# Root weights of the second half of the tokens spread by a broadcast read from DRAM in place of selector products, with new instruction orders

## The chip, the cores and the metric

The kernel runs on the eight cores of one Trainium2 chip. Each core has five engines that run side by side and meet only at semaphores: TensorE (PE, matrix products into the eight banks of PSUM), VectorE (DVE), ScalarE (ACT, activation functions, each from a table that is loaded when the next function lies in another one), GpSimd (POOL) and SyncE (SP, which here only issues DMAs). Every core works on one sequence of its own, 512 tokens of 128 channels, with the same weights and without a word to the others. The metric is the device time of the slowest core in microseconds (us).

## The reference, cut to what matters

There are two layers. Each adds to `x` the product of an attention-like branch and a gate; the gate is a mixture of experts.

```python
xn = _layernorm(x)                       # layer 0
s = attention(xn)                        # 16 heads of 8, softmax over 512 tokens
g = silu(moe0(xn))                       # 2 loops: rmsnorm, router, 8 experts, z = z + mixed
x = x + s * g
xn = _layernorm(x)                       # layer 1
s = holographic(xn)                      # running sums over tokens, phases, layernorm, gelu MLP
g = silu(moe1(xn))                       # below
x = x + s * g

# moe1: two of eight experts per token
p = sigmoid(xf @ router_w.T);  top_w, sel = top_k(p, 2);  top_w = top_w / top_w.sum()
h = einsum('td,edw->etw', xf, W1e)
y = einsum('etw,ewd->etd', square(relu(h)), W2e)
out = einsum('etd,te->td', y, cw)        # cw[t, sel] = top_w
```

Since a weight is not negative, `cw * square(relu(h))` is `square(sqrt(cw) * relu(h))`. The kernel multiplies by the root of the combine weight ("gain") and then squares, so each token's eight roots are needed on all 128 partitions, where the hidden units of an expert lie.

## The kernel before, in words

All orders are written out by hand: four tables name the steps of PE, ACT, DVE and POOL in the order in which each engine issues them (`PE_ORDER` also gives each step its PSUM bank after the `@`), and semaphores keep the data right. An engine never passes a step that waits, so a step's place in its table decides what is queued behind it.

Layer 0: `u.l.c` are the first products of expert chunk c in loop l (three products of 128x512 each, lines 392 to 396), `silu` (L712) their activation, `y.l.e` the second products (L504), `wy` and `add` (ACT L727, POOL L861) the weighted sum into `z` for six experts, `share` (DVE) for two. Between the loops stands a chain: the last `share`, `ssq` on DVE, `rms` on POOL, `zs` on DVE, the transposes `xs.1` on PE, `xT` on ACT, the split into a high and a low part on DVE, then `u.1.0`. Beside the experts run the `unit` steps (L520, scores of all heads for the row maxima that `max` on DVE, L1026, takes), from operands that SP stacks by 24 DMAs (L346) once ACT and DVE have made the high and the low part of the query and key projections (`cut`, L697 and L1071). `warm` and `tick` (L489, L492) are products of ones whose result nobody reads; they fill time on PE. Then comes attention: `s` (L559, scores of four heads and 128 keys), `exp` (ACT L753), `pv` (L568, values), `o` and `norm` (DVE L1106 to L1117), `att` (L576, output projection).

Layer 1 is worked in two halves of 256 tokens; the number after the dot is the half. For half h: `x1` (L1145 to L919) and `yn` (L1153) on DVE with `scale` on POOL between them, `yT` (PE, ACT), then the router (`lg1` and `sg`, `sigmoid` on POOL L883, `rank` and `cw2` on DVE, `root` on ACT L773), the phases (`q`, `phase`, `residue`, `turns`), the magnitudes (`mag`, `tg`, `acc`, `sqrt` on ACT L770, `recip` on DVE L1206), the running sums (`wgt`, `wc`, `scan` L1201), the rotation (`rot_a` on DVE L1210, `rot` on POOL L888, `rot_b`, `mem` L1218), and the MLP over the four context parts (`hida`, `hidb` L649, `st` L639, `var`, `ga` L1232, `gelu`, `gT` L658, `mlpa` L663 and L666, `mlp` L673, `out` L1238 and L1240). Half h of the second mixture: `f.h.n` (six products, L603 to L605, experts 2n and 2n+1), `gain.h.n` (DVE L1141: relu times the roots in `shares`), `square.h.n` (ACT L792), `y2.h.n` (L631), `mix`.

`shares` (128 x 2048) is one buffer for both halves. For half 0 (`BY_DMA`) PE transposes the roots (`rT`, L378), ACT copies them into `root_t` (L779), and SP writes these 8 KB to DRAM (L360), waits, and reads them back 128 times, 1 MB (L364). For half 1 DVE splits the roots into a high and a low part (`rr`, L1127 and L1128), PE transposes both, ACT copies (L782), and for each pair n two selector products (`bc.1.n`, L620) spread one row over all partitions, which ACT copies from PSUM into `shares` (L788). The selector is made by POOL once (`choose`, L864).

Of the kernel before, what the change touches and what calls it, by code (L numbers as in the profile page):

```python
# [67 lines left out]


PE_ORDER = """  # L70
    warm.0@2 warm.1@7 warm.2@1 warm.3@0 warm.4@4 zT@7 xs.0@2 qk.0@4 lg.0@1 u.0.0@6 u.0.1@7 qk.1@3 u.0.2@0 u.0.3@6
    y.0.0@2 y.0.1@1 u.0.4@5 u.0.5@2 u.0.6@4 u.0.7@7 u.0.8@5 u.0.9@2 y.0.2@1 unit.0@4 unit.1@2 u.0.10@6 u.0.11@7
    y.0.3@0 y.0.4@6 unit.2@4 y.0.5@7 unit.3@0 unit.4@2 u.0.12@5 u.0.13@4 u.0.14@7 u.0.15@5 unit.5@2 unit.6@0 y.0.6@4
    unit.7@2 y.0.7@7 tick.0@0 unit.8@2 unit.9@4 unit.10@6 tick.1@1 tick.2@1 v@0 xs.1@2 rows@3 unit.11@0 lg.1@2
    u.1.0@3 u.1.1@4 u.1.2@5 u.1.3@6 u.1.4@4 unit.12@2 unit.13@0 u.1.5@6 y.1.0@5 u.1.6@7 y.1.1@4 unit.14@6 unit.15@2
    u.1.7@5 u.1.8@1 y.1.2@4 unit.16@0 unit.17@2 u.1.9@5 y.1.3@6 mpt.0@4 unit.18@0 unit.19@2 y.1.4@7 unit.20@4
    unit.21@0 u.1.10@6 u.1.11@2 u.1.12@3 u.1.13@6 unit.22@0 unit.23@4 u.1.14@2 u.1.15@3 unit.24@0 unit.25@6 y.1.5@2
    unit.26@4 s.0@0 y.1.6@3 unit.27@6 s.1@4 y.1.7@2 s.2@0 unit.28@4 s.3@6 pv.0@3 pv.1 s.4@0 s.5@4 unit.29@6 pv.2
    pv.3 unit.30@0 s.6@6 unit.31@4 pv.4@2 cols@3 s.7@6 s.8@0 pv.5 pv.6 s.9@6 pv.7 mpt.1@0 s.10@4 pv.8@3 s.11@6
    s.12@0 s.13@4 pv.9 pv.10 pv.11 s.14@6 pv.12@1 pv.13 s.15@4 s.16@6 s.17@2 pv.14 pv.15 s.18@4 att.0@0 s.19@6  # L80
    s.20@2 s.21@4 pv.16@1 pv.17 pv.18 pv.19 pv.20@6 yT.0@3 s.22@0 s.23@4 lg1.0@2 q.0@7 s.24@0 pv.21 s.25@2 pv.22
    s.26@0 pv.23 mag.0@2 s.27@4 pv.24@6 s.28@0 s.29@2 pv.25 pv.26 s.30@4 s.31@0 pv.27 pv.28@7 pv.29 pv.30 pv.31
    rT.0@0 att.1@7 f.0.0@6 f.0.1@7 f.0.2@0 f.0.3@5 yT.1@2 lg1.1@1 mag.1@3 q.1@2 f.1.0@3 f.1.1@1 f.1.2@6 y2.0.0@7
    y2.0.1 y2.0.2 y2.0.3 rT.1@0 bc.1.0@2 bc.1.1@0 hida.0@4 bc.1.2@3 bc.1.3@0 f.1.3@2 y2.1.0@3 y2.1.1 hidb.0 st.0@6
    hida.1@0 y2.1.2 hidb.1 st.1@6 y2.1.3 mlpa.0@7 mlpa.1@6 gT.0@5 gT.1@4 mlp.0 mlp.1
"""

ACT_ORDER = """
    w1hi.0 nT xT.0 silu.0.0 tanh.0 silu.0.1 w1hi.1 silu.0.2 silu.0.3 wy.0.0 cut.0 cut.1 wy.0.1 silu.0.4 silu.0.5
    silu.0.6 silu.0.7 v_hi silu.0.8 silu.0.9 silu.0.10 silu.0.11 wy.0.2 wy.0.3 wy.0.4 wy.0.5 silu.0.12 silu.0.13  # L90
    silu.0.14 silu.0.15 sin xT.1 rows silu.1.0 silu.1.1 silu.1.2 silu.1.3 tanh.1 silu.1.4 silu.1.5 wy.1.0 silu.1.6
    wy.1.1 silu.1.7 silu.1.8 wy.1.2 silu.1.9 wy.1.3 wy.1.4 silu.1.10 silu.1.11 silu.1.12 silu.1.13 silu.1.14
    silu.1.15 wy.1.5 exp.0 exp.1 exp.2 exp.3 exp.4 exp.5 exp.6 gate.0 exp.7 exp.8 exp.9 exp.10 exp.11 exp.12 exp.13
    exp.14 exp.15 exp.16 exp.17 exp.18 exp.19 exp.20 exp.21 yT.0 exp.22 exp.23 exp.24 exp.25 exp.26 tg.0 exp.27
    exp.28 exp.29 exp.30 exp.31 root.0 rT.0 sqrt.0 turns.0 yT.1 tg.1 square.0.0 square.0.1 sqrt.1 square.0.2
    square.0.3 root.1 rT.1 bc.1.0 bc.1.1 square.1.0 square.1.1 bc.1.2 bc.1.3 turns.1 squares.0 mix.0 square.1.2
    squares.1 square.1.3 gelu.0 mix.1 gelu.1 gT.0 gT.1
"""

DVE_ORDER = """  # L100
    w1lo.0 split0.0 route_a.0 route_b.0 w1lo.1 cut.0 cut.1 trig max.0 max.1 max.2 max.3 max.4 max.5 max.6 share.0.6
    max.7 share.0.7 ssq max.8 zs v max.9 split0.1 max.10 max.11 route_a.1 route_b.1 max.12 max.13 max.14 max.15
    neg.0 v_lo max.16 max.17 mpt.0 max.18 max.19 max.20 max.21 max.22 max.23 max.24 max.25 max.26 max.27 share.1.6
    max.28 share.1.7 max.29 o.0 max.30 max.31 neg.1 w1g mpt.1 o.1 gate.0 norm.0 norm.1 o.2 norm.2 o.3 norm.3 x1.0
    yn.0 o.4 norm.4 sg.0 phase.0 split.0 residue.0 o.5 rank.0 wgt.0 wc.0 cw2.0 o.6 norm.5 norm.6 o.7 acc.0 norm.7
    scan.0 x1.1 rot_a.0 yn.1 recip.0 sg.1 split.1 acc.1 gain.0.0 gain.0.1 gain.0.2 gain.0.3 rank.1 cw2.1 rr.1
    phase.1 residue.1 gain.1.0 gain.1.1 rot_b.0 mem.0 wgt.1 wc.1 scan.1 gain.1.2 recip.1 rot_a.1 rot_b.1 mem.1 mix.0
    gain.1.3 var.0 var.1 ga.0 ga.1 mix.1 out.0 out.1
"""
# [1201 lines left out]
```

## Time and profile before

| | |
|---|---|
| device time, 3 runs | median 162.94 us (159.68 to 163.74) |
| profiled execution, device time | 160.07 us |
| its span, slowest core | 158.3 us (all cores 156.9 to 158.3) |
| busy: PE, DVE, ACT, POOL | 146.2, 124.2, 99.6, 53.3 us |
| chain that ended last, by engine | PE 71%, DVE 9%, ACT 5%, DMA 4%, issue 3%, POOL 3% |
| mean granted TensorE clock | 1.000 on seven cores, 0.986 on core 3 |

The span runs from the first to the last instruction; 1.8 us of the device time lie around it. The rows below are of the slowest core, core 6, where nothing else is said. A matmul's end is modelled, so a busy PE is a PE with work in it, not one at its peak. In a timeline a bracket gives the idle time ahead of an instruction and what ended it. The trace names some buffers by the tensor that shares their place (`hid` for phases, `x` for `x1`, `w_sb` for the MLP's `ga` and `gT`, `v_sb` for `v2`).

### The profile page before, as it was taken

The page shows a single profiled execution, that of the slowest core. Times are in us where ns is not written, and L with a number is a line of the kernel's source. Part 1 is how long each engine was busy: PE and PEld are TensorE (multiplying, and loading weights), DVE is VectorE, ACT ScalarE, POOL GpSimd, SP SyncE. Part 2 cuts the span into 40 slices and gives each one's busy share as a digit, 9 for nine tenths or more (in the row PEclk, how much of TensorE's full clock was granted, in tenths as well). Part 3 has the DMA queues.
Part 4 walks back from the last instruction along what each step waited for, and adds up shares of the span by engine and source line. Part 5 has one row for each costly group of instructions (what it writes and reads, how often), then busy time and mean ns, then how long its engine had stood idle before and what let it go on. Part 6 is the DMA issues. An engine that isn't in the chain of part 4 may idle for free.

```text
span 158.3 us, 3094 instructions; the slowest of 8 cores (156.9 to 158.3 us)
## 1 busy us (share of the span) xinstructions
PE 146.2 (92%) x1126; PEld 107.7 (68%) x1126; DVE 124.2 (78%) x315; ACT 99.6 (63%) x176; POOL 53.3 (34%) x60
## 2 busy tenths in 40 slices
...
GB/s 134 195 285 315 318 106 68 103 108 55 4 0 0 0 0 4 0 17 0 2 4 0 4 10 8 4 0 0 4 2 72 195 4 0 2 0 4 0 0 66
DMA packets 3729, 8.29 MB, mean 52 GB/s; under 512 B 633, under 2 KB 1922, under 8 KB 3330
## 3 DMA queue, kind: packets, MB, share of 16 engines
...
q8 instruction: 9, 0.15, 0.4%
...
## 4 chain that ended last, share of the span: by engine, by line
PE 71%; DVE 9%; ACT 5%; DMA 4%; issue 3%; POOL 3%; SPq 2%; DVEq 0%; POOLq 0%
PE ps L504 17%; PE ps L568 7%; PE ps L559 6%; PE ps L520 5%; PE ps L392 5%; PE ps L649 5%; PE ps L396 4%; PE ps L393 4%; PE ps L576 2%; PE ps L631 2%; DMA x_in_sb<-in_x 2%; DMA q_st<-squares 2%; SPq L346 2%; PE ps L492 2%; DVE fr L1141 2%
## 5 line engine op out<-in xcount | busy, mean ns | idle before, releaser
L1026 DVE TENSOR_REDUCE smax<-ps 128x2 f32<-128x1024 f32 x32 | 37.8, 1217 | 8.1 <-PE ps L520 7.8
L753 ACT ACTIVATE probs<-ps 128x1024 f32<-128x1024 f32 x32 | 30.7, 1025 | 3.8 <-PE ps L559 3.7
L504 PEld LDWEIGHTS ps<-w_sb,hid 128*128 128x128 f32 x256 | 30.1, 192 | 2.4 <-issue 1.6
L504 PE MATMUL ps<-w_sb,hid 128*128 128x128 f32 x256 | 31.6, 278 | 0.0
L712 ACT ACTIVATE hid<-ps 128x512 f32<-128x512 f32 x32 | 18.7, 606 | 10.3 <-PE ps L396 9.2
L861 POOL TENSOR_TENSOR z<-z,part_y 128x512 f32<-128x512 f32 x12 | 15.3, 1278 | 23.3 <-ACT part_y L727 23.1
L727 ACT ACTIVATE part_y<-ps,cw 128x128 f32<-128x128 f32 x48 | 13.8, 374 | 11.1 <-PE ps L504 9.2
L568 PE MATMUL ps<-probs,v_aug 128*32 128x256 f32 x256 | 17.8, 386 | 0.2 <-ACT probs L753 0.2
L392 PE MATMUL ps<-x_hi,w_hi 128*128 128x512 f32 x32 | 14.1, 440 | 0.0
L559 PEld LDWEIGHTS ps<-q_st,k_st 32*128 32x128 f32 x128 | 8.9, 183 | 6.7 <-ACT probs L753 3.3
L559 PE MATMUL ps<-q_st,k_st 32*128 32x256 f32 x128 | 13.0, 311 | 0.4 <-DVE o_sb L1106 0.2
L396 PE MATMUL ps<-x_lo,w_hi 128*128 128x512 f32 x32 | 12.7, 397 | 0.0
L393 PE MATMUL ps<-x_hi,w_lo 128*128 128x512 f32 x32 | 12.5, 392 | 0.0
L820 POOL TENSOR_SCALAR rstd_d<-mv 128x2 f32<-128x2 f32 x2 | 0.5, 232 | 35.1 <-DVE mv L919 35.1
L520 PE MATMUL ps<-k_st,q_st 32*128 32x512 f32 x64 | 10.7, 489 | 1.1 <-DMA q_st<-squares 1.1
L568 PEld LDWEIGHTS ps<-probs,v_aug 128*32 128x32 f32 x256 | 6.3, 108 | 6.4 <-ACT probs L753 2.1
L631 PE MATMUL ps<-v_sb,fr 128*128 128x128 f32 x64 | 8.1, 278 | 0.7 <-ACT fr L792 0.7
L631 PEld LDWEIGHTS ps<-v_sb,fr 128*128 128x128 f32 x64 | 7.6, 192 | 0.9 <-ACT fr L792 0.9
L520 PEld LDWEIGHTS ps<-k_st,q_st 32*128 32x128 f32 x64 | 4.3, 181 | 5.5 <-issue 3.3
L392 PEld LDWEIGHTS ps<-x_hi,w_hi 128*128 128x128 f32 x32 | 6.0, 188 | 2.8 <-issue 2.0
L649 PE MATMUL ps<-w1g,work 128*128 128x257 f32 x32 | 7.8, 386 | 0.0
L489 PE MATMUL ps<-ones_row 128*128 128x512 f32 x10 | 6.4, 801 | 1.4 <-DVE ones_row L997 1.4
...
## 6 DMA issues: line engine op xcount, KB each, us to landing
...
w_sb<-in_w SPq DMA_DIRECT2D x1, 1024.0 KB, 12.6
shares<-scr_r SPq DMA_DIRECT2D x1, 1024.0 KB, 6.0
...
```

Of the source, the lines that this page charges most:

```text
L392: e.matmul(u, hi[:, cols], m_hi, start=True, stop=False)
L393: e.matmul(u, lo[:, cols], m_hi, start=False, stop=False)
L396: e.matmul(u, hi[:, cols], m_lo, start=False, stop=True).then_inc(done, 1)
L504: i = e.matmul(bank[:, t * P:(t + 1) * P], hid[:, m % RING, t * P:(t + 1) * P], w2_sb[:, m, :], start=c == 0, stop=c == 1)
L520: i = e.matmul(pair[:, k, :], q_st[rows_, j, t * P:(t + 1) * P], k_st[rows_, j, :], start=True, stop=True)
L559: i = e.matmul(pair[:, g % 2, j % 2 * HS:(j % 2 + 1) * HS], k_st[rows_, j, kt * P:(kt + 1) * P], q_st[rows_, j, span(h)], start=True, stop ...
L568: i = e.matmul(bank[32 * a:32 * a + 32, 0:HS], v_aug[:, kt * H + HJ * g + j, :], probs[:, v % PROBS, a, :], start=kt == 0, stop=kt == NT - ...
L631: i = e.matmul(bank[:, t * P:(t + 1) * P], fr[:, n, k * HS + t * P:k * HS + (t + 1) * P], v2_sb[:, 2 * n + k, :], start=n == k == t == 0, ...
L649: i = e.matmul(pair[:, t % HT, 0:G1 + 1], ctxt[:, c, t * P:(t + 1) * P], w1g[:, c, :], start=c == 0, stop=c == CTX - 1)
L712: a(hid[:, c % RING, :], bank_of("u", loop, c), ACT.Silu).then_inc(w.h_ok, 1)
L753: a(probs[:, v % PROBS].rearrange("p (u c) n -> p u (c n)", u=2), pair_of("s", v), ACT.Exp, scale=float(HD) ** -0.5).then_inc(w.p_ok, 1)
L1026: e.tensor_reduce(smax[:, t, at_:at_ + HJ + 1:HJ], pair_of("unit", n), AX.X, ALU.max).then_inc(w.max_ok, 1)
```

## The change

`BY_DMA` becomes `(0, 1)`. The code for this path was there, so nothing else in it is edited: for half 1, too, the roots are transposed as they are (8 rows in place of 16), copied into `root_t` once the first write to DRAM is done, written, and read back into `shares` once all four gains of half 0 are done. `rr.1`, the four `bc.1.n` steps on PE and on ACT, and `choose` are gone. All four tables are replaced.

```diff
-BY_DMA = (0,)
+BY_DMA = (0, 1)
 PE_ORDER = """
-    warm.0@2 warm.1@7 warm.2@1 warm.3@0 warm.4@4 zT@7 xs.0@2 qk.0@4 lg.0@1 u.0.0@6 u.0.1@7 qk.1@3 u.0.2@0 u.0.3@6
-    y.0.0@2 y.0.1@1 u.0.4@5 u.0.5@2 u.0.6@4 u.0.7@7 u.0.8@5 u.0.9@2 y.0.2@1 unit.0@4 unit.1@2 u.0.10@6 u.0.11@7
-    unit.7@2 y.0.7@7 tick.0@0 unit.8@2 unit.9@4 unit.10@6 tick.1@1 tick.2@1 v@0 xs.1@2 rows@3 unit.11@0 lg.1@2
...
+    warm.0@0 warm.1@0 warm.2@7 warm.3@7 zT@0 xs.0@6 qk.0@3 lg.0@5 u.0.0@7 u.0.1@4 u.0.2@6 u.0.3@7 qk.1@0 y.0.0@6
+    y.0.1@1 u.0.4@3 u.0.5@6 u.0.6@2 u.0.7@0 y.0.2@5 u.0.8@4 u.0.9@2 u.0.10@3 u.0.11@0 unit.0@6 unit.1@4 unit.2@2
+    unit.8@0 y.0.6@3 y.0.7@2 unit.9@4 unit.10@0 tick.0@7 warm.4@7 rows@6 tick.1@3 xs.1@5 tick.2@6 lg.1@7 u.1.0@1
...
 ACT_ORDER = """
-    w1hi.0 nT xT.0 silu.0.0 tanh.0 silu.0.1 w1hi.1 silu.0.2 silu.0.3 wy.0.0 cut.0 cut.1 wy.0.1 silu.0.4 silu.0.5
+    w1hi.0 nT xT.0 tanh.0 silu.0.0 silu.0.1 silu.0.2 w1hi.1 cut.0 silu.0.3 cut.1 wy.0.0 wy.0.1 silu.0.4 silu.0.5
...
-    square.0.3 root.1 rT.1 bc.1.0 bc.1.1 square.1.0 square.1.1 bc.1.2 bc.1.3 turns.1 squares.0 mix.0 square.1.2
+    exp.29 exp.30 exp.31 sqrt.0 root.0 rT.0 turns.0 yT.1 tg.1 turns.1 square.0.0 root.1 rT.1 square.0.1 sqrt.1
...
```

The first place is VectorE just ahead of and behind the start of layer 1's second half (`x1.1`, L1145). Before, the two running sums of half 0 stand ahead of it and the first rotation of half 0 (L1210, L1211) fills the wait for POOL behind it:

```order
L1201 SCALAR_TENSOR_TENSOR scan<-ones_row,wc 128x256
L1201 SCALAR_TENSOR_TENSOR scan<-ones_row,ws 128x256
L1145 SCALAR_TENSOR_TENSOR x<-ps,gate 128x256
L1147 TENSOR_TENSOR x<-x,x_in_sb 128x256
L916 BN_STATS bn<-x 128x6 x2
L919 BN_AGGR mv<-bn 128x2 x2
L1210 TENSOR_TENSOR hid<-scan,hid 128x256
L1211 TENSOR_TENSOR hid<-scan,hid 128x256
L1153 TENSOR_SCALAR yn<-x,mv,rstd_d 128x128 x2
```

The same place now, with the split of half 0 (L925, L927) ahead and the weighting of half 0 (`wc.0`, L1197 and L1198) in the wait:

```order
L925 CAST y_hi<-yT 128x256
L927 TENSOR_TENSOR y_lo<-yT,y_hi 128x256
L1145 SCALAR_TENSOR_TENSOR x<-ps,gate 128x256
L1147 TENSOR_TENSOR x<-x,x_in_sb 128x256
L916 BN_STATS bn<-x 128x6 x2
L919 BN_AGGR mv<-bn 128x2 x2
L1197 TENSOR_TENSOR wc<-hid,cos_phi 128x256
L1198 TENSOR_TENSOR ws<-hid,sin_phi 128x256
L1153 TENSOR_SCALAR yn<-x,mv,rstd_d 128x128 x2
```

So half 0's sums and first rotation have moved behind `x1.1`. The second place is VectorE from the gains to the second half's rotation. Before, where L1210 and what follows are already half 1's:

```order
L1141 SCALAR_TENSOR_TENSOR fr<-ps,shares 128x512 x2
L1214 TENSOR_TENSOR mem<-wc,hid 128x256
L1215 TENSOR_TENSOR mem<-hid,ws 128x256
L1218 SCALAR_TENSOR_TENSOR work<-mem,inv 128x256 x2
L1195 SCALAR_TENSOR_TENSOR hid<-hid,yT 128x256
L1197 TENSOR_TENSOR wc<-hid,cos_phi 128x256
L1198 TENSOR_TENSOR ws<-hid,sin_phi 128x256
L1201 SCALAR_TENSOR_TENSOR scan<-ones_row,scan,wc 128x256
L1201 SCALAR_TENSOR_TENSOR scan<-ones_row,scan,ws 128x256
L1141 SCALAR_TENSOR_TENSOR fr<-ps,shares 128x512
L1206 RECIPROCAL inv<-inv 128x256
L1210 TENSOR_TENSOR hid<-scan,hid 128x256
```

Now, where the rows shown end with half 1's sums, ahead of all four gains of half 1 and `mix.0`:

```order
L1201 SCALAR_TENSOR_TENSOR scan<-ones_row,wc 128x256
L1201 SCALAR_TENSOR_TENSOR scan<-ones_row,ws 128x256
L1206 RECIPROCAL inv<-inv 128x256
L1210 TENSOR_TENSOR hid<-scan,hid 128x256
L1211 TENSOR_TENSOR hid<-scan,hid 128x256
L1214 TENSOR_TENSOR mem<-wc,hid 128x256
L1215 TENSOR_TENSOR mem<-hid,ws 128x256
L1218 SCALAR_TENSOR_TENSOR work<-mem,inv 128x256 x2
L1197 TENSOR_TENSOR wc<-hid,cos_phi 128x256
L1198 TENSOR_TENSOR ws<-hid,sin_phi 128x256
L1201 SCALAR_TENSOR_TENSOR scan<-ones_row,scan,wc 128x256
L1201 SCALAR_TENSOR_TENSOR scan<-ones_row,scan,ws 128x256
```

Two gains of half 1 that stood ahead of the rotation of half 0 now follow the sums of half 1, and all four stand ahead of half 1's rotation. The third place is TensorE where the selector products (L620) stood, from the second products of half 0 (L631) on. Before:

```order
L631 MATMUL ps<-v_sb,fr 128x128 x16
L378 MATMUL ps<-c_first,root_r 16x128 x2
L620 MATMUL ps<-w_hi,w_lo 128x256 x4
L649 MATMUL ps<-w1g,work 128x257 x4
L620 MATMUL ps<-w_hi,w_lo 128x256 x4
L603 MATMUL ps<-y_hi,v_hi 128x256
```

Now the transposes of the roots (L378) stand ahead of the second products of half 0, behind the first of half 1's first products (L603 to L605) and `hida.0` (L649):

```order
L649 MATMUL ps<-w1g,work 128x257 x4
L603 MATMUL ps<-y_hi,v_hi 128x256
L604 MATMUL ps<-y_hi,v_lo 128x256
L605 MATMUL ps<-y_lo,v_hi 128x256
L603 MATMUL ps<-y_hi,v_hi 128x256
L604 MATMUL ps<-y_hi,v_lo 128x256
L605 MATMUL ps<-y_lo,v_hi 128x256
L378 MATMUL ps<-c_first,root 8x128 x2
L631 MATMUL ps<-v_sb,fr 128x128 x16
```

Everything behind L378 on TensorE now waits for `root.1`; three of half 1's four first products have moved behind L631.

## Rows read from the trace of the kernel before

**Rows 1.** Busy time by stretch: span, PE, PEld, DVE, ACT, POOL, PEclk, DMA share, GB/s.

```profile
8.38:26.75 18.37, 16.52 (x100) 13.38 (x100) 15.49 (x43) 11.97 (x25) 7.85 (x10) 1.00 0.71 225
26.75:82.25 55.50, 55.48 (x372) 43.78 (x372) 46.28 (x86) 29.89 (x70) 24.38 (x24) 1.00 0.09 23
82.25:116.80 34.55, 33.75 (x414) 18.39 (x414) 26.50 (x82) 30.73 (x34) 5.17 (x5) 1.00 0.01 4
116.80:120.02 3.22, 2.24 (x24) 2.21 (x21) 3.05 (x9) 2.63 (x6) 0.00 (x0) 1.00 0.01 3
120.02:145.79 25.77, 22.76 (x157) 19.93 (x156) 23.87 (x61) 16.99 (x30) 8.13 (x9) 1.00 0.11 42
145.79:156.02 10.23, 9.08 (x61) 7.50 (x60) 5.75 (x20) 5.33 (x11) 1.78 (x4) 1.00 0.00 0
```

**Rows 2.** Timeline, TensorE: the first unit step and its wait.

```profile
26.75 0.63 PE L520 MATMUL ps<-k_st,q_st 32*128 32x512 f32 x4 [1.11 <-DMA q_st<-squares]
```

**Rows 3.** Chain that ended last in order of time, between the loops: start, us, what.

```profile
43.15 0.86 PE ps L492 x2
...
44.97 1.91 PE ps L492 x4
46.88 0.89 PE ps L511 x8
...
50.26 0.33 PE ps L392
```

**Rows 4.** Timeline around the start of the second half, three engines.

```profile
116.90 0.45 DVE L1106 STREAM_TRANSPOSE o_sb<-ps 128x256 f32<-128x256 f32 x1
...
117.81 0.38 PE L378 MATMUL ps<-c_first,root 128*8 128x128 f32 x2 [0.98 <-ACT root L773]
...
118.23 0.36 ACT L779 COPY root_t<-ps 8x256 f32<-8x256 f32 x1 [0.56 <-PE ps L378]
...
119.25 0.66 DVE L1201 TENSOR_TENSOR_SCAN scan<-ones_row,ws 128x256 f32<-128x256 f32 x1
...
119.89 0.35 SPq L364 DMA_DIRECT2D shares<-scr_r  x1
...
120.02 0.42 DVE L1145 SCALAR_TENSOR_TENSOR x<-ps,gate 128x256 f32<-128x256 f32 x1
```

**Rows 5.** Issues by line: KB each, us from issue to landing.

```profile
shares<-scr_r SPq DMA_DIRECT2D x1, 1024.0 KB, 6.0
```

**Rows 6.** Timeline, VectorE in the second half.

```profile
121.93 0.42 DVE L1211 TENSOR_TENSOR hid<-scan,hid 128x256 f32<-128x256 f32 x1
...
123.79 1.75 DVE L1206 RECIPROCAL inv<-inv 128x256 f32<-128x256 f32 x1
...
127.06 2.46 DVE L1141 SCALAR_TENSOR_TENSOR fr<-ps,shares 128x512 f32<-128x512 f32 x4
...
129.44 0.70 DVE L1180 TENSOR_SCALAR sp<-sp 128x16 f32<-128x16 f32 x1
...
133.23 0.17 DVE L1127 CAST root_r<-root 128x16 fp32r<-128x16 f32 x1 [0.28 <-ACT root L773]
...
145.71 0.41 DVE L1123 SCALAR_TENSOR_TENSOR mix<-mixt,ps 128x256 f32<-128x256 f32 x1
```

**Rows 7.** Timeline: selector products, and their copies on ScalarE.

```profile
134.64 0.70 PE L620 MATMUL ps<-w_hi,w_lo 16*128 16x256 f32 x4 [0.50 <-issue]
...
135.14 1.07 ACT L788 COPY shares<-ps 128x512 f32<-128x512 f32 x2 [0.60 <-PE ps L620]
```

**Rows 8.** Busy time by stretch on core 3, columns as above.

```profile
120.00:125.00 5.00, 3.87 (x27) 3.44 (x28) 4.20 (x14) 2.22 (x4) 1.75 (x3) 1.00 0.63 210
125.00:130.00 5.00, 4.71 (x26) 4.34 (x25) 4.89 (x11) 3.56 (x7) 4.29 (x3) 0.66 0.02 3
```

**Rows 9.** Timeline, the end: TensorE's last transposes and the last VectorE instruction.

```profile
151.78 1.04 PE L658 MATMUL ps<-c_first,w_sb 128*128 128x128 f32 x8
...
155.60 0.42 DVE L1240 TENSOR_TENSOR zs<-zs,x 128x256 f32<-128x256 f32 x1
```

More of the change, by code:

```diff
@@ L76 @@
[L76 to L85, printed above, removed]
+    warm.0@0 warm.1@0 warm.2@7 warm.3@7 zT@0 xs.0@6 qk.0@3 lg.0@5 u.0.0@7 u.0.1@4 u.0.2@6 u.0.3@7 qk.1@0 y.0.0@6
@@ new lines @@
+    u.1.11@3 mpt.0@1 unit.21@4 unit.22@6 u.1.12@2 u.1.13@1 unit.23@4 unit.24@2 y.1.5@0 u.1.14@4 u.1.15@1 unit.25@6
+    unit.26@4 y.1.6@3 s.0@0 unit.27@6 s.1@4 y.1.7@2 s.2@6 s.3@0 pv.0@3 unit.28@4 pv.1 unit.29@6 pv.2 pv.3 s.4@0
+    unit.30@4 s.5@2 s.6@6 cols@0 s.7@4 s.8@2 pv.4@1 unit.31@6 pv.5 s.9@4 pv.6 pv.7 mpt.1@2 s.10@4 s.11@2 s.12@0
+    pv.8@7 pv.9 pv.10 s.13@4 s.14@2 pv.11 pv.12@6 s.15@0 pv.13 s.16@2 pv.14 pv.15 s.17@0 s.18@4 s.19@2 att.0@7
+    pv.16@0 s.20@4 s.21@2 s.22@6 pv.17 pv.18 pv.19 s.23@4 s.24@2 yT.0@1 pv.20@0 lg1.0@1 q.0@6 mag.0@1 pv.21 s.25@6
@@ L86 @@
+    s.26@4 pv.22 pv.23 s.27@2 s.28@6 pv.24@1 pv.25 s.29@2 s.30@4 pv.26 pv.27 s.31@6 pv.28@0 pv.29 pv.30 pv.31
+    att.1@2 rT.0@7 f.0.0@3 f.0.1@7 f.0.2@0 yT.1@1 lg1.1@1 q.1@6 mag.1@1 f.0.3@2 hida.0@4 f.1.0@6 rT.1@1 y2.0.0@3
+    y2.0.1 y2.0.2 y2.0.3 f.1.1@2 hida.1@0 f.1.2@7 hidb.0 f.1.3@6 y2.1.0@2 mlpa.0@7 st.0@3 y2.1.1 hidb.1 st.1@3
+    y2.1.2 y2.1.3 mlpa.1@4 gT.0@0 gT.1@3 mlp.0 mlp.1
 """
 ACT_ORDER = """
-    w1hi.0 nT xT.0 silu.0.0 tanh.0 silu.0.1 w1hi.1 silu.0.2 silu.0.3 wy.0.0 cut.0 cut.1 wy.0.1 silu.0.4 silu.0.5
@@ L90 @@
[L90 to L94, printed above, removed]
```

34 lines of the change are left out of this document (20 added, 14 removed).

## The prediction

> **What bounds the kernel now.** I read the stretches first: one row each for the stretches into which the program falls, with borders at the first product, the first unit step, the end of `y.1.7`, the end of `pv.31`, the start of `x1.1`, the end of `mem.1` and the last VectorE instruction [rows 1]. From 8.38 to 82.25 TensorE sets the pace: 16.52 of 18.37 us and then 55.48 of 55.50 us are filled, and the one larger hole behind the opening waits is the 1.11 us that the first unit step waits for its stacked operands [rows 2]. From 82.25 to 116.80 TensorE (33.75 of 34.55) and ScalarE (30.73, nearly all of it the 30 exponentials of this stretch) are both close to full. From there on it turns: between 116.80 and 145.79 VectorE is busy for 3.05 of 3.22 and 23.87 of 25.77 us, TensorE for less, and in the last 10.23 us a chain of short steps runs from engine to engine. The chain that ended last gives TensorE 71% over the whole span; that share is an average over stretches with different limits, so I price each edit in its own stretch.
>
> **The sum's own time.** The profiled execution took 160.07 us, 158.3 of them its span. The three runs shown have a median of 162.94 and reach from 159.68 to 163.74, so the profiled one lies 2.87 below the median. The sum is made against 160.07.
>
> **What is removed.** Eight selector products on TensorE (four in 0.70 [rows 7], so about 1.4 in all), four copies on ScalarE (two in 1.07, so 2.1), the selector on POOL, and `rr.1` on VectorE, 0.28 of waiting and two operations of 0.17, together about 0.6 [rows 6]. All of it lies in the stretch from 120.02 to 145.79, except the selector, which lies in POOL's idle time. There VectorE sets the pace, so only its 0.6 counts; the products and copies are worth nothing as long as VectorE ends later than they do, and 1.4 if TensorE did.
>
> **What is added.** One more trip through DRAM. For half 0 it took from the end of the copy at 118.59 to the landing 6.0 after the issue at 119.89, thus 7.3 us [rows 4, 5]. I take the same for half 1, where no other large transfer is on its way. Whether that is hidden is worked out below.
>
> **The new orders, stretch by stretch.**
>
> *Up to the end of y.1.7.* `cut.0` and `cut.1` now stand ahead of `wy.0.0` on ScalarE, and two more `u` steps stand ahead of `unit.0` on TensorE. Operands come earlier and the wait comes later, so I count its 1.11 as gone. Against that, the chain between the loops stays as long as it was: from the end of `y.0.7` at 43.15 to `u.1.0` at 50.26 [rows 3]. Before, it covered four units, `v` and `rows`, and three products of ones (0.86 and 1.91). Now it covers two units, `rows` and four products of ones. Two units (three took 0.96 between 44.01 and 44.97, so 0.64) and `v` (0.89) have to be done where TensorE is full. 1.53 - 1.11 = +0.4. Bounds: -0.5 (the chain gets shorter by what it no longer covers, at most about 0.9) and +1.5 (the wait stays).
>
> *Up to the end of pv.31.* The same steps in another mix. ScalarE idles once more (`gate.0` two exponentials earlier, `s.4` behind `pv.3`) and once less (three `s` steps ahead of `att.0`). I take 0, with bounds of -0.8 (all of TensorE's idle time [rows 1]) and +1.0 (one exponential later).
>
> *Up to x1.1.* Before, `att.1` stood behind the transposes of `root.0`, which waited 0.98, and VectorE did `acc.0` and the two sums of half 0 ahead of `x1.1`, until 119.91 [rows 4]. Now `att.1` goes first and VectorE has `o.7` (0.45), `norm.7` (0.9) and `split.0` (0.75) left, once `norm.6` is done, 0.35 behind `pv.31`. So `x1.1` comes 2.45 behind `pv.31` in place of 3.22: -0.75. Bounds: -1.3 (VectorE free at `pv.31`, only `o.7`, `norm.7` and the last part of `att.1`) and 0.
>
> *From x1.1 to mem.1.* What moved out from ahead of `x1.1` comes back here, in VectorE's fullest stretch: two sums of 0.66 or a little more (1.35), and two rotation operations of 0.42 (0.8), since `wc.0` now takes the gap that they filled. The fourth gain of half 1 (2.46 / 4 = 0.62) and `mix.0` (0.41) moved from behind `mem.1` to ahead of it [rows 6]. 1.35 + 0.8 + 0.62 + 0.41 - 0.6 for `rr.1` = 2.6. Of that I take off 0.5: before, a tiny operation at 129.44 lasted 0.70, and it need not meet the same company again. +2.1. Bounds: +0.8 (TensorE, not VectorE, held `mem.1` for part of it) and +3.2 (nothing taken off).
>
> *From mem.1 to the end.* Before, all four transposes waited at 151.78 behind both `mlpa` steps, and `mlp.0` started with `mlp.1` still to come; the end was 10.23 behind `mem.1` [rows 1, 9]. Now `mlpa.0` and `st.0` are done by then and `mlp.0` runs while `gelu.1` ends. `var.0`, `ga.0`, `var.1`, `ga.1` with POOL in between take 5.0 in a row, then half a `gelu` 0.45, transposes 0.35, two copies 1.1, half of the second products 1.0 and `out.1` 0.9 with a few hundredths each: 9.1. -1.1. Bounds: -1.7 and +0.3 (TensorE late with `hidb.1`).
>
> Sum: +0.4 + 0 - 0.75 + 2.1 - 1.1 = +0.65, so 160.7 us.
>
> **Is the second broadcast hidden?** Adding VectorE's steps up from the start of `x1.1`: `cw2.1` ends at 13.1, `root.1` (behind `turns.1` and a table load) at 13.5, its copy at 14.3, and the data are there at 14.3 + 7.3 = 21.6. `gain.1.0` is VectorE's turn at 23.0. It is hidden with 1.4 to spare; SP passes it ahead of nothing but the output.
>
> **TensorE's wait for root.1.** TensorE is through with `f.1.0` about 9.6 behind `x1.1` and then stands at `rT.1` until 13.6. Nothing on the path waits there, but the granted clock may fall. Core 3 shows it: after five microseconds with 3.87 filled the clock was 0.66 in the next five, part of them at 1.2 GHz, and the core's span was no longer for it; core 6, with the same holes, stayed at 2.4 GHz [rows 1, 8]. By core 6 this costs nothing. By core 3 the products behind `rT.1` run at half speed for a while, 1.7 us of TensorE's time, of which VectorE hides all but about 0.3. The Trainium skill, "TensorE: Matmul & The Clock Gate", section "Why this matters for your kernels", asks that long idle gaps between bursts of products be avoided, since the clock goes back to half after them. By that rule this new order is the worse one, the wait being the longest of the program, and the sum would be 161.0.
>
> **Rivals.**
> 1. *TensorE sets the last 40 us after all* (faster). The chain that ended last speaks for it, with TensorE in most of its pieces there; 23.87 against 22.76 busy speaks against it. Then the moved VectorE work is hidden and 1.4 of products leave: 0.4 - 0.75 - 1.4 - 1.1 = -2.85, 157.2 us.
> 2. *The clock falls at the start* (slower). One of five warm-up products is gone there; the idle time ahead of `zT` grows by about a microsecond. If the clock then stands at 1.2 GHz as long as on core 3 (a third of 5 us missing, 1.7 us of TensorE's time [rows 8]), where TensorE is the bound behind it: 162.4 us.
> 3. *The second broadcast is late* (slower). It decides from 8.7 us on, in place of 7.3, and each microsecond beyond costs one, as all four gains of half 1 and `mem.1` stand behind it on VectorE. A transfer of 9 in place of 6.0 gives +1.6, 162.3; one of 12 gives 165.3. Against it: nothing else is on the queue then.
> 4. *The orders even out* and the path is as long as before: 160.1, inside the first case's range.
>
> **How the numbers follow.** Forecast (with rival 4) 0.52, its own range 159.4 to 162.0; rival 1 0.16; rival 2 0.17; rival 3 0.08; 0.07 for several bounds on one side. The time given is the forecast's, 160.7. The range goes from 158.4, inside rival 1, to 164.2: the bounds above with rivals 2 and 3, and the fact that the runs of one kernel spread over 4 us, with the sum made on one near their low end. A change of about 2%, 3.2 us, is what a measurement of this kernel can tell from no change. Below 156.9 lies only rival 1 with another bound on its side: 0.07. Above 163.3 lie a late broadcast of more than 10.5 us, or rival 2 with upper bounds: 0.15. The rest, 0.78, is within.
>
> **What would show it.** Right: no wait ahead of the first unit step; `x1.1` about 2.5 behind the end of `pv.31`; `mem.1` about 28 behind `x1.1` with VectorE full between; the second broadcast landed before `gain.1.0` starts; the end about 9 behind `mem.1`. Wrong: VectorE idle ahead of `gain.1.0`, a clock under 1.00 in the first 15 us, TensorE idle for long in the experts of loop 1, or `mem.1` no later behind `x1.1` than before.

## The result, and the profile after

The changed kernel took 165.69 us in the median of 6 runs (165.41 to 166.15), the kernel before 161.73 beside it: a ratio of 1.0351, 95% interval 1.0318 to 1.0383. It is slower by 3.5%, where 160.7 and no change that can be told were predicted, and the time lies above the range. Some executions of any kernel here are longer than its others because a few cores show a lower granted clock, and the ratios leave those out; of the changed kernel every execution has such cores (at least one with 0.958), so that this loss stands in its ratio.

Span and granted TensorE clock of each core, profiled execution after:

```profile
core 0: 163.7 us, clock 0.958
core 1: 159.7 us, clock 0.989
...
core 3: 160.7 us, clock 0.979
core 4: 159.4 us, clock 0.989
core 5: 162.5 us, clock 0.968
core 6: 162.1 us, clock 0.968
core 7: 159.6 us, clock 0.989
```

Two losses lie on top of each other: all cores are longer than before (156.9 to 158.3), cores 1, 2, 4 and 7 by 1.4 to 3.0 us, and cores 0, 3, 5 and 6 lose up to 4 more. Busy time by stretch, with the borders of [rows 1]: all six of core 1, and the first of core 0.

```profile
8.47:28.37 19.90, 17.87 (x104) 14.46 (x104) 16.29 (x43) 14.15 (x31) 6.36 (x8) 1.00 0.67 215
28.37:82.50 54.13, 54.13 (x369) 42.07 (x368) 45.68 (x85) 26.58 (x66) 24.03 (x25) 1.00 0.06 17
82.50:117.27 34.77, 34.18 (x416) 19.03 (x415) 25.61 (x77) 31.15 (x35) 5.30 (x5) 1.00 0.01 4
117.27:119.72 2.45, 2.29 (x20) 2.02 (x19) 2.14 (x8) 1.22 (x3) 0.00 (x0) 1.00 0.00 0
119.72:147.10 27.38, 22.78 (x145) 19.81 (x144) 25.76 (x66) 16.95 (x29) 8.65 (x9) 0.94 0.20 78
147.10:157.46 10.36, 9.20 (x68) 8.10 (x66) 4.79 (x18) 4.70 (x10) 1.77 (x4) 1.00 0.01 2
```

```profile
8.40:32.36 23.96, 21.93 (x104) 17.68 (x105) 17.24 (x43) 14.15 (x30) 6.55 (x8) 0.79 0.58 181
```

From the second stretch on the two cores agree within 0.1 us. The whole difference between them, and most of the loss, is in the opening, which the prediction took as unchanged. Timelines of core 0 there, of VectorE, GpSimd and TensorE:

```profile
8.74 2.17 DVE L1014 TENSOR_SCALAR zs<-z,rms_n 128x128 f32<-128x128 f32 x4 [0.49 <-POOL rms_n L821]
```

```profile
7.62 1.01 POOL L821 TENSOR_TENSOR rms_n<-rms_n,minus_half 128x4 f32<-128x4 f32 x1
8.58 1.80 POOL L835 MEMSET v_aug<- 128x2048 f32 x1
```

```profile
8.40 0.63 PE L378 MATMUL ps<-c_first,z 128*128 128x128 f32 x4 [0.59 <-DVE z L1009]
11.06 1.09 PE L537 MATMUL ps<-c_first,zs 128*128 128x128 f32 x4 [2.03 <-DVE zs L1014]
11.94 1.92 PE L478 MATMUL ps<-nT,c_first 128*128 128x512 f32 x2
```

The four operations of `zs` by themselves (least, median and largest time of one in ns, then when the first and the last started), on this core and on core 6 before:

```profile
L1014 DVE TENSOR_SCALAR zs<-z,rms_n x4: 274/944/1721, 8.7 to 10.6; 128x128 f32<-128x128 f32 x4
```

```profile
L1014 DVE TENSOR_SCALAR zs<-z,rms_n x4: 279/280/285, 8.7 to 9.3; 128x128 f32<-128x128 f32 x4
```

`v_aug` is now the first word of GpSimd's table. Its fill starts the moment `rms_n` is done, and so does VectorE's `zs`, which needs `rms_n`; `zs` takes 2.17 us, where it took 0.87 before, and one of its four operations 1.72 us, where none took 0.29. TensorE, done with `zT`, stands empty for 2.03 us, and `xs.0` starts at 11.06, where it started at 9.75. Behind the hole core 0's products run at half speed (`xs.0` 1.09 in place of 0.63, the two of L478 1.92 in place of 1.02). Busy time by stretch on core 0, then on core 1, which had the same hole:

```profile
10.00:15.00 5.00, 3.94 (x13) 2.89 (x14) 2.63 (x7) 0.69 (x1) 0.61 (x2) 0.53 0.96 312
15.00:20.00 5.00, 5.00 (x13) 3.99 (x14) 4.08 (x24) 2.00 (x5) 0.00 (x0) 0.50 0.83 306
```

```profile
10.00:15.00 5.00, 3.87 (x21) 2.90 (x22) 3.93 (x16) 1.20 (x3) 0.68 (x2) 1.00 0.95 300
15.00:20.00 5.00, 5.00 (x35) 4.27 (x34) 4.55 (x18) 4.91 (x11) 0.00 (x0) 1.00 0.80 301
```

Core 0 has gone to the lower level, 1.2 GHz, for some 10 us; core 1 has stayed at 2.4. The stretches as the start of `xs.0` and then lengths (first and last rows of the timelines, borders as above), last column the end of the last VectorE instruction:

| kernel, core | xs.0 | to y.1.7 | to pv.31 | to x1.1 | to mem.1 | to the end | end |
|---|---|---|---|---|---|---|---|
| before, 6 | 9.75 | 72.50 | 34.55 | 3.22 | 25.77 | 10.23 | 156.02 |
| after, 1 | 11.13 | 71.37 | 34.77 | 2.45 | 27.38 | 10.36 | 157.46 |
| after, 0 | 11.06 | 75.44 | 34.67 | 2.50 | 27.39 | 10.35 | 161.41 |

Core 0 after against core 6 before: +1.31, +2.94, +0.12, -0.72, +1.62, +0.12, together 5.39, which is the difference of the two spans (163.7 - 158.3).

### The profile page after: what moved, and what is told of

It is laid out like the page before. It is cut to its first block and busy times, and to the rows that moved or that the text cites. A ratio compares the mean times of both kernels' runs of the same rounds, so it can differ in the third digit from the quotient of the medians.

```text
span 163.7 us, 3067 instructions; the slowest of 8 cores (159.4 to 163.7 us)
## 1 busy us (share of the span) xinstructions
PE 150.9 (92%) x1118; PEld 111.1 (68%) x1118; DVE 124.5 (76%) x313; ACT 96.8 (59%) x172; POOL 52.1 (32%) x59
## 5 line engine op out<-in xcount | busy, mean ns | idle before, releaser
L392 PE MATMUL ps<-x_hi,w_hi 128*128 128x512 f32 x32 | 14.8, 462 | 0.0
L396 PE MATMUL ps<-x_lo,w_hi 128*128 128x512 f32 x32 | 13.5, 423 | 0.0
L393 PE MATMUL ps<-x_hi,w_lo 128*128 128x512 f32 x32 | 13.5, 421 | 0.0
L520 PE MATMUL ps<-k_st,q_st 32*128 32x512 f32 x64 | 9.3, 489 | 0.0
L489 PE MATMUL ps<-ones_row 128*128 128x512 f32 x10 | 7.4, 896 | 1.4 <-DVE ones_row L997 1.4
L649 PE MATMUL ps<-w1g,work 128*128 128x257 f32 x32 | 8.4, 408 | 0.0
L631 PE MATMUL ps<-v_sb,fr 128*128 128x128 f32 x64 | 8.3, 281 | 0.0
L392 PEld LDWEIGHTS ps<-x_hi,w_hi 128*128 128x128 f32 x32 | 6.6, 207 | 1.7 <-issue 0.7
L631 PEld LDWEIGHTS ps<-v_sb,fr 128*128 128x128 f32 x64 | 7.6, 191 | 0.3 <-ACT fr L792 0.2
L396 PEld LDWEIGHTS ps<-x_lo,w_hi 128*128 128x128 f32 x32 | 6.6, 205 | 1.6
```

Source lines behind the costliest of these rows:

```text
L392: e.matmul(u, hi[:, cols], m_hi, start=True, stop=False)
L393: e.matmul(u, lo[:, cols], m_hi, start=False, stop=False)
L396: e.matmul(u, hi[:, cols], m_lo, start=False, stop=True).then_inc(done, 1)
L631: i = e.matmul(bank[:, t * P:(t + 1) * P], fr[:, n, k * HS + t * P:k * HS + (t + 1) * P], v2_sb[:, 2 * n + k, :], start=n == k == t == 0, ...
```

## The experiments

Four series, each on one chip and beside the kernel before: the four kernels of the start; both edits, the broadcast alone and the two splices; the filled hole and the tail; the last kernel. Stretches compared between two series, or with the profile after, can come from different chips. Where no ratio is given, the lowest time of each is.

**The start: fill or warm-up?** Theory A blames the place of `v_aug`; theory B, my rival 2, the warm-up step that is missing ahead of `zT`. Four kernels set them apart.

```diff
@@ POOL_ORDER of after
-v_aug add.0.0 add.0.1
+add.0.0 v_aug add.0.1
```

> The changed kernel with one edit: on GpSimd the step v_aug (L835, a 1.80 us fill, and L837) stands behind add.0.0 and no longer first. Theory A (the fill, running from 8.64 us, holds VectorE's four zs scalings at 2.17 instead of 0.87 us, makes the first products of TensorE 1.35 us late and opens the 2.03 us hole behind which its clock falls on four cores): zs takes about 0.87 us again, xs.0 starts at about 9.8 us, the granted clock is 1.00 on all cores in the first 20 us, and the time falls by 1.4 to 5 us from 165.7 to about 161 to 162.5. Theory B (the fifth warm-up product that is missing at the start lets the clock fall): zs and xs.0 as in A, but four or so cores still show 0.5 to 0.7 between 10 and 20 us, and the time falls by the 1.35 us alone, to about 164.3. Of the tail neither expects a change: the last VectorE instruction still stands about 10.4 us behind mem.1, and mem.1 about 27.3 us behind x1.1.

```diff
@@ PE_ORDER of after
-warm.3@7 zT@0
+warm.3@7 warm.4@7 zT@0
...
-tick.0@7 warm.4@7 rows@6
+tick.0@7 warm.5@7 rows@6
```

> The changed kernel with one edit: a fifth warm-up step of TensorE (two products) ahead of zT again, v_aug still first on GpSimd. Theory A (v_aug): zs still takes about 2.2 us, the hole ahead of xs.0 is still about 2.0 us, the clock still falls on several cores, and the time stays at 165 to 166 us. Theory B (the missing warm-up): the clock is 1.00 on all cores in the first 20 us, and the time falls to about 162 us, the late start of 1.35 us staying.

```diff
@@ POOL_ORDER of before
-fold.0 v_aug add.0.0
+v_aug fold.0 add.0.0
```

> The kernel before with one edit: v_aug stands first on GpSimd, ahead of fold.0. All five warm-up steps stand. Theory A: zs goes from 0.87 to about 2.2 us, xs.0 from 9.75 to about 11.1 us, and the clock falls on several cores between 10 and 20 us; the time rises by 1.4 to 5 us, so 163 to 166.5 against 161.7. Theory B: the late start of 1.35 us is there, but the clock stays at 1.00, so about 163.0 us. A third reading, that GpSimd's fill costs VectorE nothing, expects 161.7 us and xs.0 at 9.75 us.

```diff
@@ PE_ORDER of before
-warm.3@0 warm.4@4 zT@7
+warm.3@0 zT@7
```

> The kernel before with one edit: the fifth warm-up step of TensorE (two products) left out. Theory A: xs.0 stays at about 9.75 us and the clock at 1.00, so 161.7 us within 0.8. Theory B: the clock falls on several cores between 9 and 20 us, and the time rises by 2 to 4 us, to 163.7 to 165.7.

TensorE's `xs.0` in the two changed kernels: with the fill later (core 1), and with five warm-ups and the fill first (core 2).

```profile
9.50 0.63 PE L537 MATMUL ps<-c_first,zs 128*128 128x128 f32 x4 [0.73 <-DVE zs L1014]
```

```profile
10.93 0.68 PE L537 MATMUL ps<-c_first,zs 128*128 128x128 f32 x4 [2.03 <-DVE zs L1014]
```

With the fill later, `zs` is back at 0.87, the hole at 0.73, and seven cores keep 1.00 up to 20 us; the lowest of four times is 162.63 (the others 165.37 to 180.55), beside 160.29 of the kernel before. With the fifth warm-up alone the hole is still 2.03 (1.70 on core 6), three cores fall (core 2: 0.64 and 0.68 in the two stretches from 10 to 20), and the time stays at 165.42. In the kernel before, the fill put first makes `zs` 2.17 and the hole 2.03 on seven cores (1.61 on core 6), five cores fall, and the lowest time is 167.90; that is more than A allowed, as the clock fell there a second time (last section). One warm-up fewer leaves it at 160.50 and 161.08 in its two lowest executions, where the kernel before has 160.29 and 160.58 (the ratio on record, 0.9783, 0.9627 to 0.9939, is unclear). So A holds, and B as the cause falls. Nor does the idle time ahead of `zT` part the cores of the changed kernel: it was 0.24 to 1.31 on the four that fell and 0.79 to 1.16 on the others. Whether B has a small part isn't shown: with four warm-ups one core of eight still fell in either kernel, but so did one of the first splice below, which has five. In the changed kernel it was core 5, where a weight came late as well and TensorE waited 0.57 more:

```profile
8.32 0.63 PE L378 MATMUL ps<-c_first,z 128*128 128x128 f32 x4 [1.78 <-DVE z L1009]
9.68 0.63 PE L537 MATMUL ps<-c_first,zs 128*128 128x128 f32 x4 [0.74 <-DVE zs L1014]
10.88 1.88 PE L478 MATMUL ps<-nT,c_first 128*128 128x512 f32 x2 [0.57 <-ACT nT L694]
```

**Hole or lateness?** The changed kernel with products of ones in the hole, the fill still first:

```diff
@@ PE_ORDER of after
-zT@0 xs.0@6
+zT@0 warm.5@7 warm.6@7 xs.0@6
```

> The changed kernel (v_aug first on GpSimd, four warm-up steps) with one edit: two steps of products of ones on TensorE between zT and xs.0, where it stood empty for 2.03 us. It parts the two costs of the faulty start. If the hole is what lets the clock fall, zs still takes 2.17 us and xs.0 still starts at 11.1 us or a little later, but the granted clock is 1.00 from 10 to 20 us on all cores; every core ends like the changed kernel's undisturbed ones, the last VectorE instruction at 157 to 158 us, and the time is 161 to 162.5, about 1.5 to 2 us above the kernel before instead of 4 to 5. Rival (late operands or the transfers of the opening let the clock fall, not the hole): several cores still show 0.5 to 0.7 there, and the time stays at 164 to 166.

Timeline of TensorE, core 0:

```profile
8.82 1.88 PE L489 MATMUL ps<-ones_row 128*128 128x512 f32 x4
11.01 0.63 PE L537 MATMUL ps<-c_first,zs 128*128 128x128 f32 x4 [0.31 <-DVE zs L1014]
```

The start is as late as after, the hole 0.31, and all eight cores keep 1.00 from 10 to 15 us, with four warm-ups ahead of `zT` and 0.93 to 2.02 us of idling behind them, which speaks against B once more. The ratio to the kernel before is 1.0155 (1.0090 to 1.0220), against 1.0351: the low clock is worth the 2.0% between them, about 3.2 us (an estimate, as the two ratios come from two series), and the late start with the tail is what remains. The expected 161 to 162.5 was missed (164.89). On this chip all cores of the four kernels that were traced show 0.81 from 25 to 30 us and 0.82 to 0.89 from 20 to 40, and the kernel before, not traced there, is longer too (161.84 at its lowest); what sets this off wasn't tried.

**Both edits at the start.** The diffs of the first two kernels together:

> The changed kernel with both edits at the start: v_aug behind add.0.0 on GpSimd, and a fifth warm-up step ahead of zT. If the start alone made the loss (theory A with B as its helper), zs takes 0.87 us, xs.0 starts near 9.8 us, the clock is 1.00 from 5 to 20 us on at least seven cores, and the time is that of the kernel before within 1.3 us (sum of the other measured stretches: -0.5 up to y.1.7, +0.1, -0.7, +1.6, +0.1, together +0.6). If the new tail is dear too (rival: the long wait of TensorE at rT.1 lets the clock fall there and VectorE doesn't hide it), mem.1 stands 28 us or more behind x1.1 on the slowest core and the time stays 1.5 us or more above the kernel before.

No core falls before 120 us, but the time is 164.23 (ratio 1.0239, 1.0083 to 1.0394). On cores 0 to 5 the end took 12.67 in place of 10.36; the last stretches of core 0 and of core 6:

```profile
146.26:158.93 12.67, 11.60 (x71) 10.23 (x71) 5.07 (x17) 4.64 (x10) 1.77 (x4) 0.81 0.01 4
```

```profile
146.02:156.38 10.36, 9.20 (x68) 8.10 (x66) 4.79 (x18) 4.70 (x10) 1.77 (x4) 1.00 0.01 2
```

The granted clock is 0.81, which is neither level. The same tail has 10.3 to 10.4 in after and in the kernel with the fills below, so the tail alone doesn't make it; on this chip the second splice below, with the same tail, shows 12.67 on cores 0 to 3 and 10.33 on cores 4 to 7. What sets it off wasn't tried. The Trainium skill, "TensorE: Matmul & The Clock Gate", section "Seeing it yourself", tells of a limit on current that takes a whole die to 13/16 once three of its cores run products together. 13/16 is 0.81 and agrees with the row on the first die; on the second, though, only cores 4 and 5 show it, and no run here tests the rule.

**The broadcast in the old order, and the two ends spliced.** First `BY_DMA = (0, 1)` with the tables of before, only the dropped steps taken out:

> The kernel before with the second broadcast from DRAM alone: no selector products, copies, selector or rr.1, every other step in its old order. Theory (the new VectorE order is what hides the broadcast): the shares of half 1 land about 6 us behind the copy of root.1's transposes, so near 139 to 140 us on a core whose x1.1 starts at 119.3, while gain.1.0 has its turn near 134.5; VectorE waits there 3 to 5 us, mem.1 stands 28 to 30 us behind x1.1 in place of 25.8, and the time rises by 2.5 to 4. Rival (a transfer that is hidden anyway): no wait above 0.5, and the time falls by about 0.6, rr.1's share.

VectorE and TensorE on core 1 (lines stand two earlier in this file):

```profile
141.18 1.29 DVE L1139 SCALAR_TENSOR_TENSOR fr<-ps,shares 128x512 f32<-128x512 f32 x2 [6.24 <-DMA shares<-scr_r]
```

```profile
142.68 3.75 PE L629 MATMUL ps<-v_sb,fr 128*128 128x128 f32 x16 [6.73 <-ACT fr L790]
```

VectorE waits 6.24, more than expected, and TensorE 6.73. `mem.1` comes 30.0 to 31.8 behind `x1.1`, the ratio is 1.0461 (1.0225 to 1.0696). The broadcast is issued at nearly the same time in both kernels (135.22 here, 135.36 in after), but VectorE's turn for `gain.1.0` comes at 134.94 here and at 142.03 in after: it is hidden there only because the new order gives VectorE other work.

Then the orders of after up to `pv.31`, with both edits at the start, joined to the tail of before:

> The other splice: the changed orders up to the same border, with v_aug behind add.0.0 and five warm-up steps at the start, and from there on the orders of the kernel before with its selector products. It prices the changed front without its faulty start. By stretches of the changed kernel: from xs.0 to the end of y.1.7 about 71.4 us in place of 71.4 to 72.5, 34.7 up to the end of pv.31 in place of 34.6, and 3.2, 25.8 and 10.2 behind it as before; so -0.5 us on the kernel before, within what can be told apart from nothing. By my prediction of the front (two units and v on the path, the wait for the stacked operands gone) it would be +0.4.

160.37 us, ratio 0.9985 (0.9936 to 1.0035). Behind `pv.31` `x1.1` comes 3.64 (the join costs 0.42), 25.76 and 10.22 follow. In the profiled execution core 4 fell at the start all the same (0.86 and 0.80 in the stretches from 10 to 20), behind a hole of 0.61 and a wait of 1.05 for `nT`. So the new front without its faulty start costs nothing.

The opposite join, the old front with the new tail, does not price the tail. It put `acc.0` where its operand from ScalarE comes late, VectorE waited 3.07 there and TensorE 2.85:

> A splice: all four orders of the kernel before up to pv.31, exp.31 and norm.4 (and add.1.5 on GpSimd), from there on those of the changed kernel with the second broadcast. It prices the changed tail alone. By the changed kernel's stretches on its undisturbed cores: x1.1 about 2.45 behind the end of pv.31 in place of 3.19, mem.1 27.4 behind x1.1 in place of 25.8, the last VectorE instruction 10.35 behind mem.1 in place of 10.23, so +1.0 us on the kernel before. By my prediction of the tail it would be +0.25 (-0.75, +2.1, -1.1). If the changed tail makes the clock fall on the path, mem.1 comes 28 to 29 behind x1.1 and it is +2. The start is that of the kernel before: xs.0 near 9.75, clock 1.00 up to 20 us.

```profile
113.17 1.08 PE L566 MATMUL ps<-probs,v_aug 128*32 128x256 f32 x8 [2.85 <-DVE o_sb L1104]
```

```profile
110.00:115.00 5.00, 2.15 (x20) 1.14 (x19) 4.19 (x13) 1.43 (x2) 0.00 (x0) 0.68 0.01 3
115.00:120.00 5.00, 5.00 (x44) 2.42 (x46) 2.19 (x10) 3.58 (x4) 0.00 (x0) 0.50 0.01 2
```

(Lines stand two earlier; then busy time by stretch, core 0.) What it shows is the hole again: behind it the clock fell on all eight cores, and the stretch up to `pv.31` took 38.9 to 43.3 in place of 34.6; 170.72 us.

**The tail.** Three kernels, all with both edits at the start: TensorE's holes filled; `gain.1.3` back behind `mem.1`; both.

```diff
@@ PE_ORDER
-f.0.2@0 yT.1@1
+f.0.2@0 warm.6@1 yT.1@1
-f.1.0@6 rT.1@1
+f.1.0@6 warm.7@1 warm.8@1 warm.9@1 rT.1@1
```

> The changed kernel with both edits at the start, and four steps of products of ones in the tail: one ahead of yT.1 (TensorE stood empty for 1.41 us there) and three ahead of rT.1 (2.20 us). Theory (the two holes let the clock fall, and what falls there reaches the path on some cores): the clock is 1.00 from 120 to 140 us, hida.0 takes 1.9 in place of 2.97 us, and mem.1 stands 27.4 us behind x1.1 on every core, in place of 27.4 to 28.8. Rival (VectorE hides the low clock): mem.1 moves by less than 0.3 on every core. In the earlier kernel with both edits the clock was 0.81 in the last 15 us on six cores, and the end took 12.67 in place of 10.35: if that comes from TensorE's being busier there, it is here too; if it was a matter of that run's chip, the end is 10.35.

```diff
@@ DVE_ORDER
-gain.1.2 gain.1.3 mix.0 rot_a.1 rot_b.1 mem.1 var.0
+gain.1.2 mix.0 rot_a.1 rot_b.1 mem.1 var.0 gain.1.3
@@ ACT_ORDER
-square.1.3 squares.1
+squares.1 square.1.3
```

> The changed kernel with both edits at the start, and gain.1.3 of VectorE moved back behind mem.1, into the wait that var.0 leaves while GpSimd works (mix.0 one place earlier; on ScalarE square.1.3 behind squares.1). It weighs the step of my prediction that failed, that work taken ahead of mem.1 comes back in the end stretch. If the end is a chain from mem.1 on, mem.1 stands 0.62 us earlier (26.75 behind x1.1 on an undisturbed core in place of 27.38), the end stays at about 10.4, and the kernel gains 0.6. If TensorE's work sets the end (from hidb.1 on it has no hole but 0.24 us), the end grows by 0.3 to 0.7 and the gain is 0 to 0.3.

> The edits of the two kernels above together: both edits at the start, four filling steps in the tail, gain.1.3 behind mem.1. If both theories hold, x1.1 comes 2.45 behind pv.31, mem.1 26.8 behind x1.1 and the end 10.4 behind it on every core, so about 0.3 less than the 39.2 us of the kernel before from pv.31 on, and with the front of -0.3 the time is that of the kernel before less 0.6 us: the same by any measurement, 160 to 161.5 us. If a low clock comes back in the tail, it is 162 to 164.

With the fills the clock is 1.00 from 120 to 140 us and `mem.1` stands 27.36 to 27.39 behind `x1.1` on all eight cores, where it was 27.4 to 28.7 with both start edits and no fills: the holes cost up to 1.3 us on some cores, none on others (at most 0.2 in the profile after, where it stands at 27.36 to 27.54). Ratio 1.0133 (1.0026 to 1.0241). `gain.1.3` behind `mem.1` wins 0.63 there and loses as much behind it. Busy time, from `mem.1` to the end, core 2, with the fills alone and with both edits:

```profile
147.37:157.73 10.36, 9.20 (x68) 8.10 (x66) 4.77 (x17) 4.69 (x10) 1.78 (x4) 1.00 0.00 0
```

```profile
147.11:158.09 10.98, 9.82 (x72) 8.72 (x72) 5.61 (x19) 5.24 (x11) 1.78 (x4) 1.00 0.00 0
```

Alone, without the fills, that edit gives 1.0209 (1.0101 to 1.0318); with them 1.0063 (1.0030 to 1.0097), an interval inside that of the fills alone, so the times don't show what it is worth.

**TensorE's row, or the chain over `var.1`?** One kernel more, on the last one:

```diff
@@ DVE_ORDER
-mem.0 wc.1
+mem.0 mix.0 wc.1
-gain.1.2 mix.0 rot_a.1
+gain.1.2 rot_a.1
@@ PE_ORDER
-hidb.0 f.1.3@6 y2.1.0@2 mlpa.0@7 st.0@3 y2.1.1 hidb.1 st.1@3
+hidb.0 f.1.3@3 mlpa.0@6 y2.1.0@2 y2.1.1 st.0@7 hidb.1 st.1@7
...
-gT.0@0 gT.1@3
+gT.0@7 gT.1@0
```

> The kernel with both edits at the start, four filling steps and gain.1.3 behind mem.1, and with TensorE's row in the tail made shorter: mix.0 on VectorE right behind mem.0, so that the bank of y2.0 comes free early; f.1.3 takes that bank and no longer waits 0.43 us for gain.1.0; mlpa.0 (1.2 us, needs nothing but a bank) goes ahead of y2.1.0 into what was a wait; gT.0 takes the bank of st.1, free earlier. Theory (from the wait for root.1 on TensorE stands in a row up to the last product, and that row sets the end, whatever VectorE wins at mem.1): hidb.1, which started about 1.1 us behind mem.1, starts 0.4 us or less behind it, and the end behind mem.1 shrinks from 10.98 to about 10.2, mem.1 staying near 26.75 behind x1.1. Rival (the chain from mem.1 over var.1, GpSimd, ga.1 and gelu.1 sets the end): the end stays at 10.9 to 11.0.

Busy time of the same stretch, and TensorE's timeline at `hidb.1`, on core 2 (`mem.1` ends at 145.99; lines stand one earlier):

```profile
145.99:156.36 10.37, 9.22 (x67) 8.13 (x66) 5.48 (x18) 5.23 (x11) 1.77 (x4) 1.00 0.00 0
```

```profile
146.36 1.98 PE L648 MATMUL ps<-w1g,work 128*128 128x257 f32 x8
```

`hidb.1` starts 0.37 behind `mem.1`, where it started 1.05 behind (148.16 against 147.11), `mem.1` stays at 26.76, and the end falls from 10.98 to 10.37 (10.2 was expected): it moves with `hidb.1`, while `mem.1` stands still. TensorE's row held the end; which of the three edits made it shorter isn't parted. The lowest time is 161.65 beside 161.35 of the kernel before: no version here is measurably faster than that one.

## Why the prediction was wrong, step by step

- **The opening, taken as unchanged: the step that failed.** The table of GpSimd was read for the selector only. `v_aug` at its head is 1.80 us of filling beside `zs`: +1.31 late, 2.03 of hole and, behind it, the low clock, for all of which the sum had nothing. The Trainium skill, "SBUF — State Buffer", section "SBUF: two separate sides", says that GpSimd and a VectorE operation in a two-port mode share one pair of ports, which the first to start holds for a whole instruction while the other is blocked. The trace agrees with a block: one operation of `zs` lasted 1.72 us, and `zs` ends half a microsecond behind the fill, 1.30 later than alone. In which mode `zs` ran, no run here shows.
- **Up to the end of `y.1.7`.** From `xs.0` on this took 71.37 on core 1 in place of 72.50: the wait for the stacked operands left, as predicted, and the 1.53 of units and `v` did not come back on the path: -1.1 where +0.4 stood, outside the bounds. Core 6 was the longest of the eight before (71.4 to 72.5). On cores 2 and 5 the first unit step did not wait there, and they took 71.41 and 71.40: beside them nothing was won, so the wait makes up the gain. The chain between the loops, which was to stay as long, got shorter: 6.58 from the end of `y.0.7` to `u.1.0` on core 1 (43.81 to 50.39) in place of 6.96 (43.15 to 50.11). Why the rest of the units cost nothing wasn't tried.
- **Rival 2.** Its sign came (a clock under 1.00 in the first 15 us), its cause was another and its price, 1.7, too small: about 3.2 by the filled hole, and 4.07 from core 1 to core 0. I took the wait ahead of `zT` as the gap that matters and never looked at the next one.
- **Up to `pv.31` and `x1.1`.** 0 and -0.75 predicted; +0.22 and -0.77 on core 1 [rows 4].
- **Up to `mem.1`.** +2.1 predicted, +1.61 measured, inside the bounds, VectorE full for 25.76 of 27.38.
- **TensorE's wait for `root.1`.** It was 2.20 on core 1, where 4.0 stood, and the products behind it ran at the full clock (the 32 of L631 in 4.12, twice the 1.95 to 2.05 of 16 before). The low clock of this stretch (0.66 from 125 to 130 us) stands ahead of that wait, behind a hole of 1.41 at `yT.1` that the prediction did not price, and `mem.1` is at most 0.2 later for it. What was predicted came in the kernel with both edits at the start, on core 0: there the wait was 3.83, the clock 0.66 from 130 to 135 us, the 32 took 5.25, and `mem.1` stood 28.17 behind `x1.1`.
- **The broadcast.** Hidden, as predicted, with 2.3 to spare in place of 1.4: issued at 135.36, there 4.4 later [rows 5], while `gain.1.0` has its turn at 142.03. On core 1, SP's timeline, the issue by line, and VectorE's timeline:

```profile
135.36 0.35 SPq L364 DMA_DIRECT2D shares<-scr_r  x1
```

```profile
shares<-scr_r SPq DMA_DIRECT2D x2, 1024.0 KB, 4.4
```

```profile
142.03 2.48 DVE L1141 SCALAR_TENSOR_TENSOR fr<-ps,shares 128x512 f32<-128x512 f32 x4
```

- **`mem.1` to the end: the other term that failed.** -1.1 predicted, +0.13 measured. The sum added up VectorE's chain, and TensorE's row set the end; that row stood only in the upper bound, "TensorE late with `hidb.1`". `mlp.0` did not run while `gelu.1` ended. On core 1 TensorE stood at `rT.1` for 2.20 and had next to no hole after it, up to the last products; two lines of the same row before, on core 6, follow [rows 9]:

```profile
133.18 0.38 PE L378 MATMUL ps<-c_first,root 128*8 128x128 f32 x2 [2.20 <-ACT root L773]
...
142.75 0.39 PE L603 MATMUL ps<-y_hi,v_hi 128*128 128x256 f32 x1 [0.35 <-DVE fr L1141]
...
147.53 1.90 PE L649 MATMUL ps<-w1g,work 128*128 128x257 f32 x8
...
150.08 2.03 PE L631 MATMUL ps<-v_sb,fr 128*128 128x128 f32 x16
...
153.21 1.04 PE L658 MATMUL ps<-c_first,w_sb 128*128 128x128 f32 x8
154.49 2.05 PE L673 MATMUL ps<-c_second,w_sb 128*128 128x128 f32 x16 [0.24 <-ACT w_sb L806]
```

```profile
145.72 1.90 PE L649 MATMUL ps<-w1g,work 128*128 128x257 f32 x8
...
148.27 1.14 PE L631 MATMUL ps<-v_sb,fr 128*128 128x128 f32 x8
```

`hidb.1` (L649) starts 0.43 behind the end of `mem.1`, where it started 0.07 ahead of it: +0.50. From there to the transposes (L658) it is 5.68 in place of 6.06: `mlpa.0` has left this piece, but two steps of `y2` (L631) stand in it where one stood: -0.38. Together that is the measured change within 0.01. Without the late `hidb.1` the term would thus be about -0.4 (an estimate from these rows); the rest of the -1.1 is what the row behind it still holds.

Without the opening, the stretches of core 1 add up to +0.06 against core 6 (-1.13 + 0.22 - 0.77 + 1.61 + 0.13; with the late start of 1.38 that is 1.44, the difference of the two ends). The forecast's +0.65 for the same stretches had two errors against each other, in the front and in the end; that it comes so near is luck.
